# Layer 0's edge pass of a graph network: the scores before the subtraction of the placed maxima, one-hots two units ahead

### What does this kernel compute?

```python
el = feat @ W_src + b_src
er = feat @ W_dst + b_dst
e = leaky_relu(el[src] + er[dst], 0.2)
score = e @ attn
smax = segment_max(score, dst)
ex = exp(score - smax[dst])
ssum = segment_sum(ex, dst)
out = segment_sum(el[src] * (ex / ssum[dst])[:, None], dst)
```

### Which lines change?

The ring of one-hot matrices gets a fifth buffer and is filled two units ahead instead of one. In VectorE's loop the scores of unit u are made before the placed maxima of unit u-1 are subtracted, and the one-hot comes last. In TensorE's loop the place comes first, then the add-up, the spreading of the scores, the find and the transpose of the one-hot two units ahead. ScalarE weighs before it copies the transposed one-hots.

```diff
-HOTS = 4
+HOTS = 5
@@ vector
                 make_hot(0)
+                make_hot(1)
                 for u in range(N + 2):
-                    if u + 1 < N:
-                        make_hot(u + 1)
                     if 1 <= u <= N:
                         dve.wait_ge(s["scored"], u)
                         if u > 1:
@@
                     if u < N:
                         lift(u)
+                        measure(u)
                     if 1 <= u <= N:
                         come_near(u - 1)
-                    if u < N:
-                        measure(u)
                     if u >= 2:
                         add(u - 2)
+                    if u + 2 < N:
+                        make_hot(u + 2)
@@ tensor
                 turn(0)
+                turn(1)
                 find(0)
                 for u in range(N + 2):
-                    if u + 1 < N:
-                        turn(u + 1)
+                    if 1 <= u <= N:
+                        place(u - 1)
                     if u >= 2:
                         add_up(u - 2)
-                    if 1 <= u <= N:
-                        place(u - 1)
+                    if u < N:
+                        spread_scores(u)
                     if u + 1 < N:
                         find(u + 1)
-                    if u < N:
-                        spread_scores(u)
+                    if u + 2 < N:
+                        turn(u + 2)
@@ scalar
                 keep_turned(0)
+                keep_turned(1)
                 for u in range(N + 1):
-                    if u + 1 < N:
-                        keep_turned(u + 1)
                     if u >= 1:
                         weigh(u - 1)
+                    if u + 2 < N:
+                        keep_turned(u + 2)
```

### What did one profiled run look like?

The page is one execution under the profiler, slowest core; times in us unless marked ns, Lnnn a source line. Parts: engine busy times, 40 slices in busy tenths (PEclk is TensorE's granted clock), DMA queues, the critical chain, the costliest instruction groups (busy, mean ns, idle before and its releaser), DMA issues. The chain is left out here.

```text
span 9690.4 us, 92226 instructions
## 1 busy us (share of the span) xinstructions
PE 6009.2 (62%) x26290; PEld 4543.5 (47%) x26290; DVE 4839.1 (50%) x13537; ACT 2031.8 (21%) x5038; POOL 4546.5 (47%) x4412
## 2 busy tenths in 40 slices
PE   0012207888886875555655555553975777776699
PEld 0001105777774443333544333342863666664466
DVE  7773406888884542222243222274113677777533
ACT  0001003444443220000120000022222233333322
POOL 0467775666660027777104777702010777773000
PEclk9998658999997987777777777775987777777799
DMA  0001003333330133333102333301971333331000
GB/s 13 6 2 35 10 2 101 82 83 83 82 83 16 34 115 105 105 105 105 31 12 70 105 105 105 102 5 39 313 244 30 86 92 91 91 91 52 12 14 20
DMA packets 404417, 697.22 MB, mean 72 GB/s; under 512 B 154143, under 2 KB 267784, under 8 KB 403421
## 3 DMA queue, kind: packets, MB, share of 16 engines
q0 software_dynamic: 206848, 480.68, 18.3%
q1 hardware_dynamic: 197076, 210.68, 6.9%
HBM read 631.46 MB, written 59.47 MB: 71 GB/s over the span
## 5 line engine op out<-in xcount | busy, mean ns | idle before, releaser
L658 POOL DMA_INDIRECT att_rows<-el_table,dst_order_row x1520 | 1629.3, 1072 | 768.7 <-issue 394.9
L641 PE MATMUL sum_sum<-sum_rows,sum_hot 128*125 128x256 f32 x3520 | 1250.8, 518 | 972.2 <-DMA sum_rows<-el_table,dst_order_row 472.3
L641 PEld LDWEIGHTS sum_sum<-sum_rows,sum_hot 128*125 128x125 f32 x3520 | 857.4, 255 | 1366.1 <-issue 1015.7
L602 POOL DMA_INDIRECT sum_rows<-rel_table,src_order_row x880 | 835.6, 950 | 894.3 <-ACTq L593 626.5
L602 POOL DMA_INDIRECT sum_rows<-el_table,dst_order_row x880 | 835.7, 950 | 810.5 <-ACTq L593 542.7
L554 POOL DMA_INDIRECT dst_order_record<-records,dst_order_row x784 | 835.1, 1065 | 583.0 <-PEq L458 297.1
L624 DVE TENSOR_TENSOR gnn_acc<-gnn_acc,sum_sum 125x256 f32 x440 | 181.0, 411 | 1588.8 <-PE sum_sum L641 1583.4
L790 PE MATMUL att_turn_p<-ident,att_hot 128*125 128x128 f32 x880 | 155.1, 299 | 476.3 <-DVE att_hot L668 476.3
L800 PE MATMUL att_found<-gnn_to_dst,att_hot_t 125*128 x1760 | 437.5, 392 | 2.2 <-DVE att_high L739 1.1
L658 POOL DMA_INDIRECT dst_order_record<-el_table,dst_order_row x240 | 288.1, 1200 | 311.3 <-SPq L960 238.5
L824 PE MATMUL att_sum<-att_rows,att_hot 128*125 128x261 f32 x1760 | 427.7, 385 | 2.4 <-ACT att_rows L862 2.4
(11 more groups left out here) (775 smaller groups left out, 12526.8 us busy)
## 6 DMA issues: line engine op xcount, KB each, us to landing
block_w<-in_L_ffn_W_dram SPq DMA_DIRECT2D x112, 512.0 KB, 6.3
block_w<-in_L_ffn_W_dram SPq DMA_DIRECT2D x56, 1024.0 KB
att_rows<-el_table,dst_order_row POOLq DMA_INDIRECT x1520, 2.8
rel_table<-open_st SPq DMA_DIRECT2D x25, 784.0 KB
sum_rows<-rel_table,src_order_row POOLq DMA_INDIRECT x880, 2.7
sum_rows<-el_table,dst_order_row POOLq DMA_INDIRECT x880, 2.7
dst_order_record<-records,dst_order_row POOLq DMA_INDIRECT x784, 2.3
pairs<-zeros SPq DMA_DIRECT2D x1, 7168.0 KB
```

Source lines behind the costliest of these rows:

```text
L602: nc.gpsimd.indirect_dma_start(rows[l][:, g, :], None, table, bass.IndirectOffsetOnAxis(ap=o["row"][:, k:k + 1], axis=0)).then_inc(s[f"row ...
L641: last = nc.tensor.matmul(slot(u), hot[u % HOTS_S][:, g, :], rows[l][:, g, :], start=(g == 0), stop=(g == G - 1))
L658: nc.gpsimd.indirect_dma_start(rows[l][:, g, 0:width], None, table, bass.IndirectOffsetOnAxis(ap=o["row"][:, k:k + 1], axis=0)).then_inc(s ...
```

### What were the times without the change?

| what | value |
|---|---|
| time, median of 3 runs | 9694.9 us (9691.59 to 9709.12) |
| profiled execution, its own time | 9692.5 us |
| span of the profiled execution | 9690.4 us |
| busy over the span: TensorE, VectorE, ScalarE, GpSimd | 62%, 50%, 21%, 47% |
| the edge pass of layer 0: first to last dot product (L744) | 1508.2 to 2928.1 us |
| transposes of the one-hots, L790, x880 | 155.1 us busy |
| matmuls of find, L800, x1760 | 437.5 us busy |
| matmuls of add-up, L824, x1760 | 427.7 us busy |
| dot products, L744, x880 | 319.9 us busy, 418 ns each |
| weighing of rows on ScalarE, L862, x880 | 375.8 us busy, 498 ns each |

### What did the forecast say?

Three close limits were expected: TensorE at 5.79 us a unit, VectorE at 5.59 and a loop of 5.56 plus hand-overs, with coupling taken as 5.85. 220 x (6.47 - 5.85) = 136 us saved gives 9559 us, between 9525 and 9620.

### Did it help?

The kernel now needs 1.0% less time.

| | before | after |
|---|---|---|
| median | 9695.4 us (10 runs) | 9591.2 us (10 runs) |
| ratio | | 0.990, 95% interval 0.9886 to 0.9914 |
| span of the profiled execution | 9690.4 us | 9581.7 us |
| first to last dot product of the pass (L744) | 1508.2 to 2928.1 us | 1509.8 to 2822.9 us |
| one unit in the steady part | 1300 us / 201 = 6.47 us | 1200 us / 201 = 5.97 us |

The kernel is 104 us faster. The pass gives 220 x 0.50 = 110 us by the steady units; its last dot product comes 105 us earlier. From there to the end the two kernels take the same time within 4 us (6762 and 6759 us).

A forecast was written before the change was run, and what follows sets the result against it.

The forecast's parts named there:

- the 136 us: Layer 0's edge pass: forecast saving of 220 units, each going from 6.47 to 5.85 us.
- the right wait: VectorE's wait for the placed maxima in layer 0's edge pass: 0.88 us a unit, to be filled by the change.
- The one-hot is made before the transpose asks for it: TensorE's idle time, mostly waiting for one-hots at 0.50 us a unit, would be filled by making them earlier.
- TensorE with its 5.79 us a unit as the longest of what is left: TensorE's busy time in the edge pass, 179.00 of 200 us, taken as the longest remaining limit after the change.
- The loop, 5.56 us plus hand-overs, 5.85 us in all: Scores over spread (0.70), find (1.97), lift (1.22), measures with sum (1.67) back to scores; 5.85 us a unit taken overall.
- VectorE alone needs 5.59 us: VectorE's unit time in the edge pass without its wait for the maxima: 6.47 - 0.88 = 5.59 us.
- the gathers stay hidden: GpSimd's gathers in the edge pass, about 4.9 us a unit, would not bound the time.
- The way to the other side: TensorE granted 0.88 of its clock: 5.79 us becomes 6.58, kernel about 9719 us; chance of slower 0.03.
- The 0.29 us for hand-overs and coupling: Allowance in the edge pass between the 5.56 us loop and the 5.85 us taken, because three limits lie close.

### Why was the prediction right, and where it was not?

The prediction was 9559 us within 9525 to 9620; 9591 us was measured, faster as forecast, with 104 us of the 136 us.

**The main cause.** VectorE had waited 0.88 us a unit for the placed maxima, since its subtraction stood ahead of the dot products and TensorE placed only behind the add-up. That wait is gone, and the pass takes 5.97 us a unit instead of 6.47. Each half of the change takes it away by itself. With the dot products moved ahead of the subtraction in the kernel before, and nothing else, the place ends while they run, and the kernel took 9557.4 us, ratio 0.9859. With TensorE's new order and VectorE's old one, the place ends before VectorE asks for it, and the kernel took 9622.3 us, ratio 0.9924. Both together give 9591.2 us, ratio 0.9900, a smaller gain than the dot products first give alone. The prediction named the right wait; it didn't say that one line on VectorE was enough, and that the rest of the change costs part of the gain.

**"The one-hot is made before the transpose asks for it": wrong as a reason.** Moving a step from the head of one turn of the loop to the end of the turn before leaves it between the same neighbours. With this part alone the kernel took 9696.5 us (before: 9691.1 us on that chip) and TensorE still waited 0.50 us a unit for the one-hot; with four buffers instead of five in the changed kernel it took 9584.8 us. In the changed kernel the wait is gone because find stands between spread and turn: in the unit shown the one-hot is ready at 2203.11 us, and behind find the transpose starts only at 2204.41. It isn't the only way: with only the dot products moved, spread itself comes later and the wait shrinks to 0.06 us a unit (11.1 us, 188 units).

**TensorE with its 5.79 us a unit as the longest of what is left: wrong.** With three of the four matmuls of place left out of the changed kernel, which takes 0.7 us of TensorE's work a unit away, it took 9591.5 us, no difference. With the read of find's tile number moved ahead of the wait for the scores the pass ran at 5.61 us a unit, under this "floor", with TensorE shown as busy 995 of 1000 us. Busy time counts each group to the end of its last matmul; groups that follow closely start before it, so busy time per unit is no lower bound of the period.

**The loop, 5.56 us plus hand-overs, 5.85 us in all: the right loop, mis-sized.** The limit after the change is scores, spread, find, lift, measure. That it binds is shown by one dot product of four left out: 0.35 us less in the loop gave 9528.4 us. It measured 5.95 to 6.10 us from start to start, 5.97 us on average, instead of 5.85. The short term is the step from spread to find: counted as spread's 0.70 us, it took 0.88 to 1.02 (0.89 on average), because TensorE reads find's tile number into a register between them, behind a wait for the scores. With the read moved ahead of that wait it took 0.54 us and the kernel 9509.6 us, ratio 0.9811. The remaining hand-overs are 0.12 us from find to lift, 0.04 and 0.05 us elsewhere. So 0.12 us a unit were missed, 26 us of the 32, and more than that lies in an instruction that the timeline doesn't list.

The Trainium skill, "TensorE: Matmul & The Clock Gate", section "Architectural detail: the array is 16× 32×32, not 1× 128×128", says that TensorE's queue can pull weight loads ahead of matmuls in flight. The trace agrees where nothing stands between: with the early read find's weight loads start at 2202.16, 0.10 us ahead of its first matmul and 0.26 us before spread is shown to end (2202.42). With the read between, they start at 2202.58, 0.01 us ahead and 0.17 us after that end (2202.41); they weren't pulled past it.

**Find behind spread makes the loop, and the read in it the cost.** In the kernel before, find ran ahead of spread. The change put it behind, where the next scores need it through spread's and its own time. With the dot products first and TensorE's old order a unit takes 5.85 us, with the new order 5.97. But with the read out of the loop the new order is the faster one, 9509.6 us against 9557.4. No run moves find alone, so what its place costs without the read isn't shown.

**The place first doesn't bring the gain.** Alone in the kernel before it took 9769.7 us, 0.7% slower: TensorE stood 1.04 us a unit waiting for the maxima with two more groups behind. Most of that loss, an estimated 54 of 73 us, is TensorE's clock, which fell to 0.50 there 32 times for 3.4 us each. At full clock a unit took 6.56 us, still no gain over 6.47.

**Right:** that VectorE alone needs 5.59 us (5.61 us when it no longer waited), that the gathers stay hidden, and that the granted clock stays at 1.00. The way to the other side was that TensorE, nearly always busy, would be granted less, 9719 us. It was busy 97% of the time in the steady part and kept 1.00. The clock fell in that part in one kernel alone, the one with the place first by itself, where TensorE stood still 1.03 us in one piece in each unit. So the clock was lost in a kernel that made TensorE wait, and in none that kept it busier.

**Luck.** The 0.29 us for hand-overs and coupling were a guess from no row. The range held because two errors worked against each other: TensorE's 5.79 us, taken for a floor, kept the estimate high, and the overlooked read filled the difference. The same change without the read in the loop took 9509.6 us, outside the range on the fast side.

### What carries over to other kernels?

Write each engine's steps as a circle of the steady state before judging a reorder of a software pipeline: a step moved across the loop's seam hasn't moved, and what counts is which step comes between a result and its next use. Then time each part of the reorder by itself: here one moved line gave 139 us and the whole change 104. Size the closed loop across engines from start to start, with register reads in it, and not from busy times, which are neither a floor nor the gap. Place a register read where a long group in flight hides it: one 0.3 to 0.5 us read in the wrong place was worth 82 us in one kernel and cost 70 us in another.

### What did the runs show of the hardware that was not expected?

- TensorE's read of a tile number behind a group of four short transposes that had waited delays the next group by 0.34 to 0.48 us; the profile shows 0.17 to 0.32 us of it as idle matmul time, "issue". Where the transposes had not waited (one dot product left out), the next group started 0.62 us after them with the read between, against 0.54 us without it. Behind the eight matmuls of the place it is not seen at all: find's weight loads follow there without a gap (in the kernel before, 2208.96 is its first matmul, the place ends at 2209.10). The Trainium skill, "DMA: Bandwidth & Descriptors", section "Latency and other measured facts", gives about 600 ns as the floor of a `tensor_load`. It doesn't say from what memory, no run here shows that this read is one, and the runs see only the part that isn't hidden, so they neither bear the figure out nor contradict it.
- TensorE's clock fell in a kernel that made TensorE wait. With the place alone moved ahead of the add-up, it stood still 1.03 us in one piece in each unit, and every 5 to 7 units the granted clock was 0.50 (1.2 GHz) for 3.4 us; eight matmuls of the add-up took 3.69 us in such a stretch and 2.01 us outside. The kernels before and after, with 0.50 us a unit and no such wait, kept 1.00 from 1600 to 2800 us, and so did the kernel with three of the four place matmuls left out, which waited 0.66 us a unit. What makes the clock fall isn't shown.
- A VectorE dot product of 128x256 takes 482 ns with its starting value from memory and 419 ns with a constant: 63 ns each, enough to use up what a folded addition saves (9526.0 against 9509.6 us).
- A small VectorE operation put between two dependent ones costs less than its length: come_near, 0.27 us from its start to that of the next operation, lengthened the way from lift to the first dot product by 0.17 us.
